# Second attention in column tiles, and its output product in plain fp32

### Which function is being tuned?

```python
def _L1_xattn_ref(query, key, value, Wq, Wk, Wv, Wo):
    DIM = 512; NUM_HEADS = 32; NUM_KV_HEADS = 8
    HEAD_DIM = DIM // NUM_HEADS
    ...
    scores = jnp.einsum('bhqd,bhkd->bhqk', q, k) * scale
    probs = jax.nn.softmax(scores, axis=-1)
    out = jnp.einsum('bhqk,bhkd->bhqd', probs, v)
    out = out.transpose(0, 2, 1, 3).reshape(b, sq, DIM)
    return out @ Wo
...
    x = x + _L0_xattn_ref(_layernorm(x, axis=-1), ctx_4096, ...)
    x = x + _L0_ffn_ref(_layernorm(x, axis=-1), L0_ffn_weight)
    x = x + _L1_xattn_ref(_layernorm(x, axis=-1), ctx_4096, ctx_4096, ...)
    x = x + _L1_ffn_ref(_layernorm(x, axis=-1), ...)
    return x
```

### Which lines change?

- `v1` is widened to 32 columns for each key/value head (16 values, a one, zeros). It is now the stationary operand and the transposed probabilities stream: head i of a unit writes partitions 32i to 32i + 31, so the four heads of a unit lie in four column tiles. Two units (a pair) share one half of a bank.
- `raw_out1` (ScalarE) copies a pair to SBUF, `back1` transposes it back, `out_norm1` norms it, `transpose_out1` turns it once more and `out_oT` (ScalarE) copies it. There are four such chunks in place of three spans.
- `output1` multiplies each chunk in fp32 with Wo as it landed. The high and low parts of Wo and of the attention's output are not made.
- The transposed probabilities have four buffers in place of two, and attending runs in pairs at n = 2, 4, 6. The first unit's probabilities and half of the last unit's are copied out by ScalarE. The high part of `w1` is made by GpSimd, not by ScalarE. One `keep_clock` product in the loop goes.

```diff
-HV = HD1 + 1
+TILE = P // 4
+CHUNKS1 = UNITS // 2
...
-        v1 = sb("v1", [P, KVH, HV], F32)
+        v1 = sb("v1", [P, KVH, TILE], F32)
...
-        oT = aT[0]
+        free1 = raw[PIECES.index(("o", G - 2)) % N_RAW]
         Pr1 = [Pr, S]
-        PT1 = [PT, Ksb]
+        PT1 = [PT, Ksb, free1[:, 0:D], free1[:, D:2 * D]]
+        o_raw = [free1[:, (4 + i) * 2 * P:(5 + i) * 2 * P] for i in range(2)]
         o1 = Qsb
+        oT = free1[:, 3 * D:4 * D].rearrange("p (c n) -> p c n", c=DC)
...
+        def probs1_ready(n):
+            return pt1_out[n % 2], n // 2 + (2 if n == UNITS - 1 else 1)
+        def probs1_bank(n, i):
+            return pK if n == UNITS - 1 and i >= 2 else (pQ, pV)[n % 2]
+        def out1_bank(n):
+            return pQ if n == UNITS - 1 else pX
+        def back1_bank(k):
+            return pV if k == CHUNKS1 - 1 else pA
+        def pair_cols(k):
+            return slice(k % 2 * 2 * P, (k % 2 + 1) * 2 * P)
+        def chunk_cols(k):
+            return slice(k * P, (k + 1) * P)
...
-            pool.memset(v1[:, :, HD1:HV], 1.0).then_inc(v1_ones, 1)
+            pool.memset(v1[:, :, :], 0.0).then_inc(v1_ones, 1)
+            pool.wait_ge(v1_ones, 1)
+            pool.memset(v1[:, :, HD1:HD1 + 1], 1.0).then_inc(v1_ones, 1)
 
             pool.memset(block8[:, :], 1.0).then_inc(block_chain, 1)
             pool.wait_ge(block_chain, 1)
@@ -389,7 +417,10 @@
             block_diagonal(0, 1)
             for i in range(2):
                 block_diagonal(1, i)
-            lo(("wo1", 0))
+            pool.wait_ge(w1_merged, DC)
+            pool.wait_ge(*slot_free(("w1", 0)))
+            for cols in QUARTERS:
+                pool.tensor_copy(part(("w1", 0), 0)[:, cols], source(("w1", 0))[:, cols]).then_inc(w1_hi, 1)
             lo(("w1", 0))
             power(3)
 
...
             act.wait_ge(wsb_t, 1)
             copy(wsb, pS[:, :], wsb_out)
 
-            hi(("wo1", 0))
-
             for e in range(2):
                 act.wait_ge(x2t_done, e + 1)
                 copy(xT[0][:, PAIRS[e], :], chunked(X2T[e])[:, PAIRS[e], :], x2_hi)
@@ -565,6 +595,23 @@
             evac_q1(1)
             hi_q1(1, 0)
             hi_q1(0, 1)
+            def probs1_out(n, cols=slice(0, D), half=0):
+                act.wait_ge(t1_done, n + 1)
+                wait(act, pv1_done, n // 2 - 1)
+                copy(PT1[n % 4][:, cols], probs1_bank(n, half)[:, cols], pt1_out[n % 2])
+            def raw_out1(k, units=slice(0, 2)):
+                act.wait_ge(pv1_done, k + 1 + units.start)
+                wait(act, back_done, k - 1)
+                bank = out1_bank(2 * k + units.stop - 1)
+                copy(o_raw[k % 2][:, units.start * P:units.stop * P],
+                     bank[:, pair_cols(k)][:, units.start * P:units.stop * P], o_raw_out)
+            def out_oT(k):
+                act.wait_ge(ot_done, k + 1)
+                copy(oT[:, k, :], O1T[k][:, chunk_cols(k)], oT_out)
             for n in range(UNITS):
                 act.wait_ge(max1_done, n + 1)
                 wait(act, t1_done, n - 1)
@@ -574,15 +621,18 @@
 
                 if n == 0:
                     hi_q1(1, 1)
-                if n == 2:
-                    act.wait_ge(w1_merged, DC)
-                    act.wait_ge(*slot_free(("w1", 0)))
-                if 2 <= n < 2 + DC:
-                    cols = slice((n - 2) * D, (n - 1) * D)
-                    copy(part(("w1", 0), 0)[:, cols], source(("w1", 0))[:, cols], w1_hi)
-            for r in range(2):
-                act.wait_ge(ot_done, r + 1)
-                copy(oT[0][:, OUT_CHUNKS[r], :], chunked(O1T[r])[:, OUT_CHUNKS[r], :], o_hi)
+                if n - 1 in ACT_COPIES:
+                    probs1_out(n - 1)
+                if n in (4, 6):
+                    raw_out1(n // 2 - 2)
+            out_oT(0)
+            raw_out1(2)
+            probs1_out(UNITS - 1, HALVES[0], 0)
+            raw_out1(3, slice(0, 1))
+            raw_out1(3, slice(1, 2))
+            out_oT(1)
+            out_oT(2)
+            out_oT(3)
             for e in range(2):
                 act.wait_ge(x3t_done, e + 1)
                 copy(xT[0][:, PAIRS[e], :], chunked(X3T[e])[:, PAIRS[e], :], x3_hi)
@@ -904,27 +954,37 @@
                 mm.then_inc(s1_done, 1)
 
             def probs1(n):
-                wait(pe, pt1_out, n - 1)
+                if n > 1:
+                    pe.wait_ge(*probs1_ready(n - 2))
                 for i in range(REP):
                     pe.wait_ge(exp1_done, REP * n + i + 1)
-                    mm = pe.transpose((pQ, pV)[n % 2][:, i * P:(i + 1) * P], Pr1[n % 2][:, i, :], ident[:, :])
+                    mm = pe.transpose(probs1_bank(n, i)[:, i * P:(i + 1) * P], Pr1[n % 2][:, i, :], ident[:, :])
                 mm.then_inc(t1_done, 1)
 
-            def attend1(n):
-                r, c = divmod(n, REP)
-                span = [n < end for _, end in OUT_UNITS].index(True)
-                pe.wait_ge(pt1_out, n + 1)
-                if n == 0:
-                    pe.wait_ge(v1_ones, 1)
-                if c == 0:
-                    pe.wait_ge(q1_lo, Q1_ORDER.index((1, r)) + 1)
-                if span == 2:
-                    pe.wait_ge(o1_done, 1)
-                for i in range(REP):
-                    at = (c * REP + i) * HV
-                    mm = pe.matmul(OUT_BANKS[span][:, at:at + HV], PT1[n % 2][:, i * P:(i + 1) * P],
-                                   v1[:, r * REP + i, :], start=True, stop=True)
+            def attend1(k, units=(0, 1)):
+                for u in units:
+                    pe.wait_ge(*probs1_ready(2 * k + u))
+                if k == 0:
+                    pe.wait_ge(v1_ones, 2)
+                    pe.wait_ge(q1_lo, len(Q1_ORDER))
+                wait(pe, o_raw_out, k)
+                for u in units:
+                    at = (2 * (k % 2) + u) * P
+                    for i in range(REP):
+                        mm = pe.matmul(out1_bank(2 * k + u)[i * TILE:(i + 1) * TILE, at:at + P], v1[:, k // 2 * REP + i, :],
+                                       PT1[(2 * k + u) % 4][:, i * P:(i + 1) * P], start=True, stop=True)
                 mm.then_inc(pv1_done, 1)
+            def back1(k, units=(0, 1)):
+                pe.wait_ge(o_raw_out, k + 1 + (units == (1,)))
+                if k < CHUNKS1 - 1:
+                    wait(pe, o1_done, k)
+                for u in units:
+                    at = (2 * (k % 2) + u) * P
+                    mm = pe.transpose(back1_bank(k)[:, at:at + P], o_raw[k % 2][:, u * P:(u + 1) * P], ident[:, :])
+                mm.then_inc(back_done, 1)
 
             scores1(0)
             transpose_q1(1)
@@ -932,24 +992,20 @@
             scores1(1)
             pe.wait_ge(w1_merged, DC)
 
-            def transpose_out1(span):
-
-                pe.wait_ge(o1_done, span + 2)
-                for c in range(DC)[OUT_CHUNKS[span]]:
-                    mm = pe.transpose(O1T[span][:, c * P:(c + 1) * P], o1[:, c * P:(c + 1) * P], ident[:, :])
-                mm.then_inc(ot_done, 1)
-
-            def output1(span, terms):
-
-                w = weights(("wo1", 0))
-                for a, b in terms:
-                    pe.wait_ge((o_hi, o_lo)[a], span + 1)
-                    for c in range(DC)[OUT_CHUNKS[span]]:
-                        mm = pe.matmul(pY[:, :], oT[a][:, c, :], w[b][:, c, :],
-                                       start=(span == 0 and a == 0 and b == 0 and c == 0),
-                                       stop=(span == 1 and a == 1))
-                    if span == 1 and a == 1:
-                        mm.then_inc(wo_done, 1)
+            def transpose_out1(k):
+                pe.wait_ge(o1_done, k + 1)
+                pe.transpose(O1T[k][:, chunk_cols(k)], o1[:, chunk_cols(k)], ident[:, :]).then_inc(ot_done, 1)
+            def output1(k):
+                if k == 0:
+                    pe.wait_ge(*landed(("wo1", 0)))
+                pe.wait_ge(oT_out, k + 1)
+                mm = pe.matmul(pY[:, :], oT[:, k, :], source(("wo1", 0))[:, k * D:(k + 1) * D],
+                               start=(k == 0), stop=(k == CHUNKS1 - 1))
+                if k == CHUNKS1 - 1:
+                    mm.then_inc(wo_done, 1)
 
             for n in range(UNITS):
                 probs1(n)
@@ -957,18 +1013,24 @@
                     scores1(2)
                 if n + 3 < UNITS:
                     scores1(n + 3)
-                else:
-                    keep_clock(KEEP_UNITS[n - UNITS + 3], SC[n % 3])
-                if n > 0:
-                    attend1(n - 1)
-            transpose_out1(0)
-            attend1(UNITS - 1)
-            pe.wait_ge(*hi_ready(("wo1", 0)))
-            pe.wait_ge(*lo_ready(("wo1", 0)))
-            output1(0, ((0, 0), (0, 1)))
+                if n == 6:
+                    transpose_out1(0)
+                if n in (2, 4, 6):
+                    attend1(n // 2 - 1)
+                if n in (4, 6):
+                    back1(n // 2 - 2)
```

(74 more changed lines are left out.)

### Where does the old version spend its time?

How to read it: one execution, slowest core, us unless ns; L and a number is a source line. 1 busy time by engine, 2 the same in 40 slices (tenths; PEclk the granted TensorE clock), 3 DMA queues, 4 the chain that set the end, 5 groups by cost and what they waited for, 6 DMA issues and landing times.

```text
span 171.3 us, 2507 instructions; the slowest of 8 cores (169.7 to 171.3 us)
## 1 busy us (share of the span) xinstructions
PE 164.0 (96%) x880; PEld 129.9 (76%) x880; DVE 134.5 (79%) x185; ACT 123.1 (72%) x228; POOL 35.6 (21%) x41
## 2 busy tenths in 40 slices
PE   5999999999999999999999999999999877999993
PEld 2557688768888888888888888888888345799863
DVE  0465786769689979897997989988987798977382
ACT  2154879888988996997899598698588616896110
POOL 2220000000000430300200041600001599874010
PEclk9999999999999999999999999999999999999999
DMA  4999999999999999999999999999973000000001
GB/s 113 268 318 298 327 352 336 328 354 330 331 346 334 358 331 328 346 342 327 326 321 329 340 335 352 336 329 329 342 278 138 0 4 0 0 0 6 0 0 61
DMA packets 7789, 42.38 MB, mean 247 GB/s; under 512 B 1121, under 2 KB 1377, under 8 KB 3170
## 3 DMA queue, kind: packets, MB, share of 16 engines
q1 hardware_dynamic: 7632, 41.96, 73.6%
q10 hardware_dynamic: 146, 0.26, 0.5%
HBM read 41.96 MB, written 0.26 MB: 246 GB/s over the span
## 4 chain that ended last, share of the span: by engine, by line
PE 93%; DVE 3%; issue 1%; POOL 1%; ACT 0%; POOLq 0%; DVEq 0%
PE pY L606 11%; PE pV L606 10%; PE pQ L606 10%; PE pK L606 8%; PE pV L745 4%; PE pS L688 4%; PE pX L662 4%; PE pA L709 4%; PE pK L625 4%; PE pQ L625 3%; PE pX L925 3%; PE pT L662 2%; PE pK L638 2%; PE pV L638 2%; PE pY L948 2%; PE pV L625 2%
## 5 line engine op out<-in xcount | busy, mean ns | idle before, releaser
L995 DVE TENSOR_TENSOR w_lo<-raw,w_hi 128x2048 fp32r<-128x2048 f32 (+1 forms) x45 | 70.6, 1598 | 13.2 <-ACT w_hi L400 13.2
L400 ACT ACTIVATE w_hi<-raw 128x2048 fp32r<-128x2048 f32 (+1 forms) x51 | 65.2, 1314 | 5.2 <-DMA raw<-in_w 5.2
L364 POOL TENSOR_TENSOR pb<-pb,mb 128x512 f32<-128x512 f32 x5 | 11.5, 2303 | 89.6 <-DMA pb<-in_pos_bias 89.6
L355 POOL TENSOR_TENSOR w_lo<-raw,w_hi 128x512 fp32r<-128x512 f32 x12 | 15.1, 1277 | 3.9 <-ACT w_hi L400 2.0
L439 ACT ACTIVATE Pr<-S,nmax 128x128 f32<-128x128 f32 x32 | 12.4, 393 | 0.2 <-DVE nmax L1063 0.2
L400 ACT ACTIVATE Ksb<-pK 128x512 f32<-128x512 f32 x8 | 4.8, 596 | 7.6 <-PE pK L606 7.4
L327 POOL TENSOR_TENSOR rs<-ve,mhalf 128x1 f32<-128x1 f32 x4 | 2.2, 557 | 36.1 <-DVE ve L1017 36.1
L709 PEld LDWEIGHTS pA<-PT,V 128*128 128x128 f32 x60 | 7.9, 191 | 1.2 <-issue 0.5
L688 PEld LDWEIGHTS pS<-kT,qT 128*128 128x128 f32 x64 | 8.1, 192 | 0.6 <-ACT qT L400 0.4
L688 PE MATMUL pS<-kT,qT 128*128 128x128 f32 x64 | 8.4, 275 | 0.0
L606 PE MATMUL pY<-w_hi,aT_hi 128*128 128x512 f32 x28 | 8.3, 418 | 0.0
(11 more groups left out here) (291 smaller groups left out, 375.6 us busy)
## 6 DMA issues: line engine op xcount, KB each, us to landing
raw<-in_w SPq DMA_DIRECT2D x32, 1024.0 KB, 11.4
pb<-in_pos_bias SPq DMA_DIRECT2D x8, 256.0 KB, 11.9
spare<-in_ffn_w SPq DMA_DIRECT2D x1, 1024.0 KB, 12.2
raw<-in_wq SPq DMA_DIRECT2D x1, 1024.0 KB, 8.8
raw<-in_wo SPq DMA_DIRECT2D x1, 1024.0 KB, 8.2
raw<-in_w1T SPq DMA_DIRECT2D x1, 1024.0 KB, 7.5
raw<-in_wkv SPq DMA_DIRECT2D x1, 768.0 KB, 10.8
y<-in_x ACTq DMA_DIRECT2D x1, 256.0 KB, 5.3
```

The source lines that it names most:

```text
L355: ins = pool.tensor_tensor(part(piece, 1)[:, c * n:(c + 1) * n], src[:, c * n:(c + 1) * n], part(piece, 0)[:, c * n:(c + 1) * n].bitcast(F ...
L364: pool.tensor_tensor(bias, bias, mb[:, :].unsqueeze(1).to_broadcast([P, GH, P]), ALU.add)\
L400: act.activation(dst, src, ACT.Copy).then_inc(said, 1)
L995: dve.tensor_tensor(dst, src, hi.bitcast(F32), ALU.subtract).then_inc(said, 1)
```

### How fast was the old version?

| | before |
|---|---|
| time, median of 3 runs (us) | 173.41 (172.76 to 175.48) |
| profiled execution: time / span of the slowest core (us) | 173.4 / 171.3 |
| TensorE busy | 164.0 us (96%) |
| VectorE busy | 134.5 us (79%) |
| ScalarE busy | 123.1 us (72%) |
| GpSimd busy | 35.6 us (21%) |
| share of TensorE in the chain that ended last | 93% |
| granted TensorE clock, cores 0 to 7 | 0.99 to 1.00 |

### What happened to the run time?

The edit saved 0.57% of the run time.

The changed kernel takes 172.44 us (median of 16 executions) and the kernel before 173.31 us on the same chips (16 executions). The ratio is 0.9943 with a 95% interval of 0.9916 to 0.9971, which is 0.5 to 1.5 us faster, about 1.0. Two of the changed kernel's executions, in which some cores were granted only 0.83 to 0.87 of the clock, took 190.35 and 192.00 us; the ratio is of the executions outside this slower state.

A forecast was written before the change was run, and what follows sets the result against it. TensorE was taken to set the end. A gain of 1.3 us in the loop less 0.5 lost in the tail made 0.8 us gained, so 172.6 us, range 171.2 to 174.3.

The forecast's parts named there:

- What bounds the stretch: Second attention's loop: the chain of waits lies on TensorE without a gap, 0.48, 0.47 and 0.80 us a unit.
- The floor that ScalarE sets: Second attention's loop: four exponentials need 1.25 us a unit, so it shrinks from about 1.75 only to about 1.3.
- Overlap of the tiles: V product: second pass of each head runs beside the first of the next, about 0.5 us a unit.
- The loop's gain: Six units ahead of the last transpose give 1.8 us, less about 0.5 for transposing back and an output chunk: 1.3.
- The tail: Behind the last probabilities' transpose: 5.0 us of TensorE and about 0.5 of gaps, 5.5 against 4.97, 0.5 lost.
- the small transposes: In the tail, on TensorE: 0.6 us.
- the gaps: In the tail: about 0.5 us, as the last pair goes through copy, transpose, norm, transpose and copy again.
- The split work taken from ScalarE and GpSimd was off the path.: Split work on ScalarE and GpSimd: claimed off the path, with no term in the sum.

### Why was the prediction right?

The main cause of the measured outcome, 0.6% faster, is that the four column tiles of the V product (the probabilities times V) run beside each other. A unit of four heads went from 0.80 us to 0.57 / 2 = 0.285 us of TensorE, the engine that set the end here. With all heads written to one tile, and nothing else changed, the same products took 1.86 us a pair in place of 0.57, and the stretch from the second unit's transposes to the end of the output product went from 14.12 to 19.18 us, well over the 15.17 before the change. About a third of the gain was given back by the second part of the change: with the split output product put back in the changed kernel the stretch was 0.53 us shorter, and with the fp32 output product put on the old kernel alone it was 0.67 us longer.

The ledger of the stretch, in us of the chain of waits, core 0 of each. The loop ends with the last unit's transposes, and the tail is the rest, to the end of the output product:

| | loop before | loop after | tail before | tail after |
|---|---|---|---|---|
| V product | 4.80 | 1.79 | 1.60 | 0.57 |
| transposes of probabilities, scores | 5.20 | 5.11 | | |
| pairs transposed back, normed chunks transposed | | 0.89 | 0.48 | 0.93 |
| output product | | | 2.88 | 3.44 |
| a `keep_clock` product that nobody reads | 0.21 | | | |
| waits for other engines | 0 | 0.79 | 0 | 0.60 |
| sum (rounding under 0.03) | 10.21 | 8.58 | 4.96 | 5.54 |

Point by point:

- **What bounds the stretch.** The prediction said TensorE, with no gap. It was right: before, the chain lies on it through all of the 15.17 us.
- **The floor that ScalarE sets.** The prediction read 1.25 us for a unit's four exponentials and said that the loop could not go under about 1.3 us a unit. That misread the record: the next unit's exponentials start 1.00 us after the first ones did, at 155.62 behind 154.62, since records overlap at their ends. The changed loop took 8.56 us for seven units, 1.22 each. The sum of the forecast does not use this floor. The line of the kernel before:

```profile
155.62 1.29 ACT L572 ACTIVATE S<-pT,nm 128x128 f32<-128x128 f32 x4
```

- **Overlap of the tiles.** It expected overlap only of one head's second pass with the next head's first, two products at a time and 0.5 us a unit. All four tiles ran at once, so the mechanism was half right and the term mis-sized: it measured 0.285 on average, 0.35 for the first unit of a group and 0.22 for the next, whose eight records take 0.87 in one tile. The Trainium skill, "TensorE: Matmul & The Clock Gate", Part 3 (Measured speedup vs the span model), has 2.38 times for three column tiles. The trace agrees in kind: four tiles gave 0.87 / 0.22 = 4.0 times here.
- **The loop's gain.** It was put at 1.3 us and measured 1.65. The V product gave 3.01 rather than 1.8, and 0.30 more came from a `keep_clock` product that went and from the transposes. Against this the pairs transposed back and the chunk behind them cost 0.89 and not 0.5, and TensorE now waits 0.79, for which the sum had no term: 0.48 for the third unit's exponentials, where the old order had a V product to do, and 0.31 for VectorE's copy of the sixth unit. Part of what was spent is the price of changing to column tiles and back. The first V unit of a group costs 0.13 us more than the next. Two transposes right behind a V product take 0.37 us and the same two elsewhere 0.22, four take 0.59 and elsewhere 0.44 (behind the old V product, which used no tiles, 0.48). So a change costs about 0.13 us in and 0.15 out, 4 x 0.28 = 1.1 us over the four V groups of the stretch, an estimate that stands inside the rows of the table. The Trainium skill, "TensorEngine Tiling (Array Packing)", Key Properties, says that changing the mode drains the engine; the 0.13 and 0.15 us agree with that, though no run here tells a drain from another cause.
- **The tail.** It was put at 5.5 us, 0.5 lost, and measured 5.56, 0.60 lost. Four chunks of 0.86 us came as said. The rest came out by luck: the V product took 0.57 and not 1.0, the small transposes 0.93 and not 0.6, and the gaps 0.60 and not 0.5. The gaps are VectorE's reciprocal and norm, for which TensorE has nothing ready, and the transposes include the way back from tiles and one of 0.33 us right behind the gap, where another takes 0.11.
- **"The split work taken from ScalarE and GpSimd was off the path."** This step failed for one piece. It holds for Wo and the attention's output, where leaving the split out gave nothing back. It holds for w1's high part in the old loop too, where moving it to GpSimd alone left the stretch at 15.18 us. In the changed loop it is wrong: with that copy put back on ScalarE the stretch was 1.23 us longer, 0.18 longer than before the change, and the chain ran over ScalarE, busy for 9.66 of the loop's 9.80 us. In the changed kernel ScalarE has 7.92 us of work in a loop of 8.56, some of it new copies that the tiles bring, so there is no room for four more. How much the shorter loop and how much the new copies took of that room was not separated. The move is worth nothing alone and is what lets the tiles pay.

So the nearness of 172.6 us to the 172.44 measured is in part luck. The V product was 1.6 us cheaper than thought over the stretch (1.2 in the loop, 0.4 in the tail), and waits and the transposes, dearer in part for the changes of tiling, took most of it back.

### What carries over to other kernels?

When a product with 32 or fewer output rows a head stands on TensorE's critical path, four column tiles can make it cheaper even in fp32: here by 3.3 times a pair against the same products in one tile (1.86 to 0.57 us), and by 2.8 times (0.80 to 0.285 us a unit) against the old form. Each visit cost about 0.28 us in and out, and the results have to be transposed back, so group as many such products as the buffers allow before going back. Once the bounding engine is relieved and another has taken on new work, ask anew what is "off the path": a copy that cost nothing before may hold the whole gain afterwards. A split product of three fp32r terms (0.70 us a 512-column chunk here) was cheaper on TensorE than one plain fp32 product (0.86), so drop the split only where the engines that make the parts, or the wait for them, set the end.

### What did the hardware show that was not expected?

The tiles overlapped fully in spite of two passes a head, and the weight loads did too: each load record of the V product lasts 0.106 to 0.110 us, and eight loads with their eight products pass in 0.22 us.

One core's clock fell with no gap right ahead of it. In the profile of the kernel before, core 4 had a granted clock of 0.64 on average from 158.3 to 163.0 us, a mean between its two levels of 2.4 and 1.2 GHz (1.0 and 0.5), though TensorE had been busy in all of the 0.80 us before it and had stood still for 3 of the 132 us before that. Busy time and clock of core 4, by window:

```profile
25.00:157.50 132.50, 129.47 (x734) 106.57 (x736) 114.42 (x136) 107.51 (x198) 29.57 (x24) 1.00 0.79 264
157.50:158.30 0.80, 0.80 (x10) 0.80 (x9) 0.22 (x1) 0.49 (x1) 0.00 (x0) 1.00 0.00 0
158.30:163.00 4.70, 4.70 (x16) 3.40 (x16) 1.12 (x5) 0.28 (x1) 0.00 (x0) 0.64 0.00 0
```

The columns are window, length, busy time and count of TensorE, weight loads, VectorE, ScalarE and GpSimd, the clock, and DMA (share of its engines and GB/s). The tail of this core took 6.53 us where the other seven cores took 4.96 or 4.97. Core 0 of the changed kernel had a fall of another kind: its clock was 0.68 from 12 to 17 us, and there TensorE had been busy for only 1.01 of the 3.00 us from 8 to 11, the least of all eight cores (the others 1.44 to 2.52, and their clocks were 1.00 from 12 to 17). With 169.9 us it was the slowest core, the others at 168.3 to 168.9. Since the metric is the slowest core, one such fall can be worth more than the whole change, and the stretch on a core whose clock held measures the change better than a span. What made the clock of core 4 fall was not tested.
